# Attention2 of an eight-core decoder kernel: the probabilities are normalised by VectorE behind each reciprocal, and GpSimd keeps the low parts of weights

## The chip, the cores and the metric

The kernel runs as one program on the eight cores of one Trainium2 chip. The cores exchange nothing: each one computes a quarter (64 rows) of the output of one of two batch elements and repeats for itself what it needs of the rest. The time is that of the slowest core, in microseconds (us) of device time, and the number given for a kernel is the median of several runs. Cores 0 to 3 sit on one die, cores 4 to 7 on the other.

Each core has a TensorE (PE, matrix products, with PEld for its weight loads), a VectorE (DVE), a ScalarE (ACT), a GpSimd (POOL), and a SyncE (SP) whose queue issues the transfers (DMA). Each engine works through its own instruction queue in order and waits for others on semaphores.

## The reference, cut to what matters

Four layers, each an attention and a feed-forward block. The change touches layer 2's attention ("attention2"): 32 heads of 128, 8 key/value heads, queries from the normalised x (256 rows), keys and values from the context (512 rows) and x together, 768 in all.

```python
q = rms_norm(q, q_norm_w)
k = rms_norm(k, k_norm_w)
scores = jnp.einsum('bhgqd,bhkd->bhgqk', qg, k) * scale
probs = jax.nn.softmax(scores.astype(jnp.float32), axis=-1).astype(q.dtype)
out = jnp.einsum('bhgqk,bhkd->bhgqd', probs, v)
return out @ Wo
```

The block behind it is a gated feed-forward whose weights come as packed 4-bit numbers with scales (`w1`, `w3`, `w2`); each weight is dequantised on the chip.

## The kernel before, in words

The order of work is written out by hand as one list of steps per block (`attention2_steps` for this one, block 4 in the code). Every engine walks the same list and does its own part of each step, so a step's place in the list is its place in every engine's queue. Counters that are advanced along the list give the values that the semaphores are waited for.

Most products are exact to float32 by splitting: a tile is kept as a high part (`HI`, a rounding copy, made by ACT) and a low part (`LO`, raw minus high, made by DVE or POOL), and PE multiplies high by high, low by high and high by low. `POOL_SHARE` gives the low parts of attention2's output weights (`w_o4`) and of the cross attention's key weights (`w_xk`) wholly to POOL; each comes in two pieces of 128x1024.

Attention2 has 16 units of 128 query rows (4 heads of 64 owned rows make two units), two for each of 8 key/value heads. The loop `for g in range(n_kv)` has one pass for each key/value head: it turns the probabilities of units 2g and 2g+1 (`T`), and beside that makes the scores and exponentials of the next two units and prepares the keys and queries of the ones after. The steps of a pass in their order, with what each does:

- `T` 2g and 2g+1: PE transposes the normalised probabilities (line 1003), ACT copies the high part PT_hi (1307), DVE takes the low part (1352). `QN`: PE sums squares of the queries (967), DVE scales them (1510). `S`: PE makes scores (lines 752 to 754), DVE their maximum (1520) and the bias (1525).
- `X` for both units: ACT exponentials with row sums (1300).
- `DM` (in the passes 5 and 6 here, 1628): DVE multiplies unpacked weights by their scales.
- `R` for both units: DVE takes the reciprocal of the row sum (1530), and POOL multiplies the 128x768 probabilities by it in place (1742). `p_ready` then lets PE turn them, in the next pass.
- `Wo` g-1: PE multiplies by the output weights (1034), DVE adds the result (1558; in pass 1 lines 1554 and 1555).
- `KT` g+2: PE turns keys (933), ACT and DVE write KX4 (1277, 1489). In pass 2 a piece of the value weights' `LO` follows (1496).
- `HI` and `LO` of the output weights g: ACT (1222) and POOL (1695). Then `W`: SP loads output weights g+1 into the same raw buffer once those low parts are done (the wait of line 700).
- `DS` (passes 4 and later, 1619): DVE unpacks 4-bit weights, two `tensor_scalar` operations of 128x1024 from and to SBUF.
- `QT` g+2: PE makes queries (959), ACT QX_hi and squares (1290, 1294), DVE QX_lo (1506). Passes 4 and 5 also have `HI` and `LO` of `w_xk` here, one piece each.
- `PV` g (in passes 6 and 7 `PP`): PE multiplies probabilities and values; the result goes to OX (1314, 1352) or, in `PP`, by a DVE copy to OXP (1562). In pass 5 the loads `PK` 2 (packed weights), `SC` 2 (scales), output weights 7 and `PK` 3 follow on SP. Then `KN` or `V` (keys or values of later heads) on PE.

The last pass, 7, makes no new scores: `T` 14, `Wp` 6 (line 1044, output weights read directly), `T` 15 and so on to `fold4` (1051, 1055). `DS` 2, which needs `PK` 2, stands in pass 6 on DVE ahead of the evacuation of `ck` 0 (KC, line 1636) and of `PP` 6 (OXP), and `Wp` 6 on PE waits for OXP.

Of the kernel before, what the change touches and what calls it, by code (L numbers as in the profile page):

```python
# [24 lines left out]
ALU = mybir.AluOpType  # L25
# [81 lines left out]
def slot_of(load):  # L107
    return load[0]
# [11 lines left out]
def piece(step):  # L120

    _, load, i, n = step
    size = width_of(load) // n

    share = POOL_SHARE.get(array_of(load), 0)
    return i * size, i * size + int(size * share), i * size + size
# [314 lines left out]
def build_program(nc, ins, out, blocks=8):  # L441
    ctx = ExitStack()
    with ctx:
        sems = {}

        def sem(name):
            if name not in sems:
                sems[name] = ctx.enter_context(nc.semaphore(name))
            return sems[name]

        def sb(scope, name, shape, dt=F32):
            return scope.enter_context(nc.sbuf_tensor(name, shape, dt))
# [27 lines left out]
        rinv = sb(ctx, "rinv", [P, 4])  # L480
# [137 lines left out]
        def f32(ap):  # L618
            return ap.bitcast(F32)
# [25 lines left out]
        def probs(block, u):  # L645
            return (prob if block == 2 else prob4)[u % 2]
# [14 lines left out]
        def walk(c, do):  # L661
            for block, steps in enumerate(blocks_of_steps(blocks)):
                for s in steps:
                    do(s, block)
                    c.passed(s)

        block = ctx.enter_context(nc.Block())
# [668 lines left out]
        def _(dve):  # L1336
            c = Counts()
# [9 lines left out]
            ts, tt_, stt = nc.vector.tensor_scalar, nc.vector.tensor_tensor, nc.vector.scalar_tensor_tensor  # L1347
# [10 lines left out]
            def do(step, block):  # L1358
                k = step[0]
# [154 lines left out]
                elif k == "S":  # L1514
                    u = step[1]
# [11 lines left out]
                elif k == "R":  # L1527
                    u = step[1]
                    dve.wait_ge(sem("exp"), c.at("exp"))
                    nc.vector.reciprocal(rinv[:, u % 4:u % 4 + 1], rsum[:, u % 4:u % 4 + 1]).then_inc(sem("rinv"), 1)  # L1530
                elif k == "T":
                    u = step[1]
                    for half in range(2):
# [142 lines left out]
                elif k == "rm":  # L1676
                    for half in range(2):
# [3 lines left out]
                            .then_inc(sem("g_done"), 1)  # L1681

            walk(c, do)
            dve.wait_ge(sem("g_done"), c.at("g_done"))


        @block.gpsimd
        def _(pool):
            c = Counts()

            def hi_part(dst, src):
                return nc.gpsimd.tensor_scalar(dst, src, 1.0, 1.0, ALU.mult, ALU.mult)

            def lo_part(dst, src, hi_):
                return nc.gpsimd.tensor_tensor(dst, src, f32(hi_), ALU.subtract)

            def split(parts, src, own, done):
                hi_part(parts[0], src).then_inc(sem(own), 1)
                split_count[0] += 1
                pool.wait_ge(sem(own), split_count[0])  # L1700
                lo_part(parts[1], src, parts[0]).then_inc(sem(done), 1)

            split_count = [0]

            def do(step, block):
                k = step[0]
                if k == "start":
                    nc.gpsimd.memset(neg_half[:, :], -0.5)
                    nc.gpsimd.memset(ones_bf[:, :], 1.0)
                    nc.gpsimd.memset(ones[:, :], 1.0)  # L1710
                    nc.gpsimd.memset(eps[:, :], 1e-6)
                    nc.gpsimd.memset(ident[:, :], 0.0).then_inc(sem("blank"), 1)
                    pool.wait_ge(sem("blank"), 1)
                    nc.gpsimd.affine_select(out=ident[:, :], in_=ident[:, :], compare_op=ALU.not_equal, fill=1.0, base=0,
                                            pattern=[[-1, P]], channel_multiplier=1).then_inc(sem("const"), 1)
                    pool.wait_ge(sem("const"), 1)
                    for half in (slice(0, OWN), slice(OWN, 2 * OWN)):
                        i_ = nc.gpsimd.tensor_tensor(both[:, half], ident[:, 0:OWN], ident[:, OWN:2 * OWN], ALU.add)
                    i_.then_inc(sem("folds"), 1)
                elif k == "bn":  # L1720
                    tt = step[2]
                    pool.wait_ge(sem("var"), c.at("var", 1))
                    nc.gpsimd.tensor_tensor(rstd[:, tt:tt + 1], var[:, tt:tt + 1], neg_half[:, 0:1], ALU.pow)\  # L1723
                        .then_inc(sem("rstd"), 1)
                elif k == "sums":
                    pool.wait_ge(sem("raised"), 1)
                    pool.wait_ge(sem("cz"), 1)
                    pool.wait_ge(sem("lifted"), 1)
                    nc.gpsimd.tensor_tensor(X[:, 1, :], X[:, 1, :], cz[:, :], ALU.add).then_inc(sem("shifted"), 1)
                elif k == "gate_split":  # L1730
                    pool.wait_ge(sem("dma_gate"), 16)
                    split((gate_w[0][:, :, :], gate_w[1][:, :, :]), gate_raw[:, :, :], "pool", "gate_split")
                elif k == "LO":
                    slot, (at, end, _) = slot_of(step[1]), piece(step)
                    if at < end:
                        pool.wait_ge(sem("hi_" + slot), c.at("hi_" + slot))
                        lo_part(w[slot][1][:, at:end], raw[slot][:, at:end], w[slot][0][:, at:end]).then_inc(sem("lo_" + slot), 1)
                elif k == "R":
                    u = step[1]
                    pool.wait_ge(sem("rinv"), c.at("rinv", 1))  # L1740
                    p = probs(block, u)
                    nc.gpsimd.tensor_scalar(p[:, :], p[:, :], rinv[:, u % 4:u % 4 + 1], 1.0, ALU.mult, ALU.mult)\  # L1742
                        .then_inc(sem("p_ready"), 1)

            walk(c, do)


# [90 lines left out]
```

## Time and profile before

| | before |
|---|---|
| median of 3 runs | 697.84 us (696.48 to 698.46) |
| the profiled execution | 695.71 us |
| its span, slowest core (1) | 693.9 us |
| spans of the eight cores | 680.0 to 693.9 us |
| PE busy | 659.6 us (95%) |
| DVE busy | 447.1 us (64%) |
| ACT busy | 340.2 us (49%) |
| POOL busy | 119.0 us (17%) |
| attention2 on core 1 | about 434 to 628 us |

How to read it: the span runs from the first to the last instruction of a core; the execution's time is somewhat longer. Busy shares are over the whole span, and idle time of an engine costs only where another waits for it. All times below are from the start of the named core's span. In timeline rows the columns are start, duration, engine, line, operation, output and inputs, and in brackets the idle time of the engine just before and what ended it. A row with x2 merges two operations that follow each other; its duration is that of both.

### The profile page before, as it was taken

How to read it: one execution, taken by the hardware profiler on the slowest of the kernel's cores; microseconds unless marked ns; L12 is line 12 of the kernel's file. 1: busy time of each engine (PE TensorE's matmuls, PEld its weight loads, DVE VectorE, ACT ScalarE, POOL GpSimd, SP SyncE). 2: the span in 40 equal slices, each digit the busy share in tenths (PEclk: the TensorE clock that was granted, in tenths of full speed). 3: DMA queues.
4: the chain of work that ended last, by engine and by line, in shares of the span. 5: the costliest groups of instructions: out<-in, count | busy, mean ns of one | idle time of the engine just before them, and what ended most of it. 6: DMA issues, size and time to landing. Idle time of an engine off the chain costs nothing.

```text
span 693.9 us, 10206 instructions; the slowest of 8 cores (680.0 to 693.9 us)
## 1 busy us (share of the span) xinstructions
PE 659.6 (95%) x3846; PEld 552.8 (80%) x3846; DVE 447.1 (64%) x830; ACT 340.2 (49%) x746; POOL 119.0 (17%) x122
## 2 busy tenths in 40 slices
PE   6899899999999999999999999998998999889996
PEld 2599688888888888898886788886887889758763
DVE  5777738777776777677785768324455438667623
ACT  3556527666655566566573344535557447411101
POOL 1100011222212122122221000001331236500000
PEclk9999999999999999999999999999999999999999
DMA  7567401111111111111103343135232455576910
GB/s 216 165 189 209 178 1 62 61 62 61 61 62 61 62 61 61 62 60 63 61 0 122 122 181 123 60 90 215 70 120 115 182 166 199 154 280 205 298 52 8
DMA packets 15632, 79.49 MB, mean 115 GB/s; under 512 B 2336, under 2 KB 2592, under 8 KB 8544
## 3 DMA queue, kind: packets, MB, share of 16 engines
q1 hardware_dynamic: 15584, 78.84, 34.2%
q8 instruction: 31, 0.51, 0.3%
q14 instruction: 17, 0.14, 0.1%
HBM read 78.70 MB, written 0.13 MB: 114 GB/s over the span
## 4 chain that ended last, share of the span: by engine, by line
PE 69%; DVE 12%; DMA 8%; issue 5%; ACT 3%; POOL 2%; SPq 0%; POOLq 0%; ACTq 0%; DVEq 0%
PE banks L752 16%; PE banks L754 15%; PE banks L753 15%; PE banks L1003 6%; PE banks L770 5%; PE banks L959 3%; PE banks L774 2%; DMA scale<-in_scale_w 2%; DMA raw_C<-in_w_k 2%; DMA pk<-in_packed_w 1%; DVE w_A_lo L1496 1%; PE banks L1034 1%; DVE PT_lo L1352 1%; DVE w_B_lo L1496 1%; DMA raw_B<-in_w_v 1%
## 5 line engine op out<-in xcount | busy, mean ns | idle before, releaser
L1742 POOL TENSOR_SCALAR prob<-prob,rinv 128x768 f32<-128x768 f32 x80 | 72.5, 909 | 346.2 <-DVE rinv L1530 346.2
L1307 ACT ACTIVATE PT_hi<-banks 128x384 fp32r<-128x384 f32 x160 | 70.0, 490 | 55.8 <-PE banks L1003 55.5
L1352 DVE TENSOR_TENSOR PT_lo<-banks,PT_hi 128x384 fp32r<-128x384 f32 x160 | 80.9, 546 | 0.7 <-ACT PT_hi L1307 0.7
L1003 PE MATMUL banks<-ident,prob 128*128 128x128 f32 x480 | 66.9, 275 | 5.7 <-DVE PT_lo L1352 4.9
L1003 PEld LDWEIGHTS banks<-ident,prob 128*128 128x128 f32 x480 | 54.0, 140 | 10.2 <-issue 6.1
L1300 ACT ACTIVATE prob<-banks,nbias 128x768 f32<-128x768 f32 x64 | 58.0, 907 | 4.0 <-DVE nbias L1518 3.3
L1518 DVE TENSOR_REDUCE nbias<-banks 128x1 f32<-128x768 f32 x64 | 59.9, 938 | 0.0
L752 PE MATMUL banks<-KX_hi,QX_hi 128*128 128x512 f32 (+1 forms) x160 | 56.0, 350 | 0.0
L753 PE MATMUL banks<-KX_lo,QX_hi 128*128 128x512 f32 (+1 forms) x160 | 54.3, 339 | 0.0
L754 PE MATMUL banks<-KX_hi,QX_lo 128*128 128x512 f32 (+1 forms) x160 | 54.3, 339 | 0.0
L752 PE MATMUL banks<-PT_hi,VX_hi 128*128 128x512 f32 (+1 forms) x144 | 53.2, 369 | 0.0
L754 PE MATMUL banks<-PT_hi,VX_lo 128*128 128x512 f32 (+1 forms) x144 | 51.2, 355 | 0.0
L753 PE MATMUL banks<-PT_lo,VX_hi 128*128 128x512 f32 (+1 forms) x144 | 51.1, 355 | 0.0
L1222 ACT ACTIVATE w_B_hi<-raw_B 128x512 fp32r<-128x512 f32 (+2 forms) x58 | 47.6, 837 | 3.8 <-PE banks L754 3.5
L752 PE MATMUL banks<-H_hi,w_A_hi 128*128 128x256 f32 x168 | 48.5, 289 | 0.8 <-DVE w_A_lo L1496 0.7
L754 PE MATMUL banks<-H_hi,w_A_lo 128*128 128x256 f32 x168 | 47.2, 281 | 0.0
L753 PE MATMUL banks<-H_lo,w_A_hi 128*128 128x256 f32 x168 | 47.1, 281 | 0.0
L1723 POOL TENSOR_TENSOR rstd<-var,neg_half 128x1 f32<-128x1 f32 x13 | 8.3, 637 | 208.9 <-DVE var L1387 208.9
L1222 ACT ACTIVATE w_A_hi<-raw_A 128x512 fp32r<-128x512 f32 (+2 forms) x47 | 36.4, 784 | 15.1 <-PE banks L774 7.5
L1496 DVE TENSOR_TENSOR w_A_lo<-raw_A,w_A_hi 128x512 fp32r<-128x512 f32 (+2 forms) x46 | 39.7, 870 | 6.0 <-ACT w_A_hi L1222 6.0
L1496 DVE TENSOR_TENSOR w_B_lo<-raw_B,w_B_hi 128x512 fp32r<-128x512 f32 (+2 forms) x46 | 39.7, 869 | 4.7 <-ACT w_B_hi L1222 4.7
L1352 DVE TENSOR_TENSOR OX_lo<-banks,OX_hi 128x512 fp32r<-128x512 f32 x16 | 11.1, 691 | 42.7 <-ACT OX_hi L1312 42.7
(292 smaller groups left out, 1602.4 us busy)
## 6 DMA issues: line engine op xcount, KB each, us to landing
raw_B<-in_w_o SPq DMA_DIRECT2D x15, 1024.0 KB, 5.0
raw_A<-in_w_q SPq DMA_DIRECT2D x12, 1024.0 KB, 5.0
scale<-in_scale_w SPq DMA_DIRECT2D x6, 1024.0 KB, 13.0
raw_A<-in_w_ex SPq DMA_DIRECT2D x4, 1024.0 KB, 6.1
raw_B<-in_w_ex SPq DMA_DIRECT2D x4, 1024.0 KB, 6.1
raw_C<-in_w_k SPq DMA_DIRECT2D x3, 1024.0 KB, 10.6
raw_A<-in_w_gu SPq DMA_DIRECT2D x6, 512.0 KB, 3.5
raw_Q<-in_w_q SPq DMA_DIRECT2D x3, 1024.0 KB, 7.6
```

Of the source, the lines that this page charges most:

```text
L752: nc.tensor.matmul(o, a[0], b[0], start=start, stop=False)
L753: nc.tensor.matmul(o, a[0], b[1], start=False, stop=False)
L754: return nc.tensor.matmul(o, a[1], b[0], start=False, stop=stop)
L770: nc.tensor.matmul(o, a[p], b[q], start=i + j == 0, stop=False)
L1003: m = nc.tensor.transpose(t[:, m_ * P:m_ * P + P], probs(block, u)[:, kk:kk + P], ident[:, :])
L1222: copy(w[slot][0][:, at:end], raw[slot][:, at:end], ACT.Copy).then_inc(sem("hi_" + slot), 1)
L1300: copy(probs(block, u)[:, :], S[u % 2], ACT.Exp, bias=nbias[:, u % 4:u % 4 + 1], scale=scale, accum_out=rsum[:, u % 4:u % 4 + 1]).then_inc ...
L1307: copy(turned_probs(block, u, 0, half), src, ACT.Copy).then_inc(sem("hi"), 1)
L1352: tt_(dst, src, f32(hi_), ALU.subtract).then_inc(sem(done), 1)
L1496: tt_(w[slot][1][:, at:end], raw[slot][:, at:end], f32(w[slot][0][:, at:end]), ALU.subtract)\
L1518: nc.vector.reduce_max(nbias[:, u % 4:u % 4 + 1], S[u % 2], AX.X, negate=True).then_inc(sem("bias"), 1)
L1742: nc.gpsimd.tensor_scalar(p[:, :], p[:, :], rinv[:, u % 4:u % 4 + 1], 1.0, ALU.mult, ALU.mult)\
```

## The change

In attention2 alone the multiplication by the reciprocal moves from POOL to DVE. It stands behind each reciprocal in DVE's queue and waits for it on the semaphore `rinv`. Attention1 (block 2) keeps it on POOL. The order of the steps, the loads and all else are unchanged.

```diff
@@ vector engine @@
                     u = step[1]
                     dve.wait_ge(sem("exp"), c.at("exp"))
                     nc.vector.reciprocal(rinv[:, u % 4:u % 4 + 1], rsum[:, u % 4:u % 4 + 1]).then_inc(sem("rinv"), 1)
+                    if block == 4:
+
+                        p = probs(block, u)
+                        dve.wait_ge(sem("rinv"), c.at("rinv", 1))
+                        ts(p[:, :], p[:, :], rinv[:, u % 4:u % 4 + 1], None, ALU.mult).then_inc(sem("p_ready"), 1)
@@ gpsimd engine @@
-                elif k == "R":
+                elif k == "R" and block == 2:
                     u = step[1]
                     pool.wait_ge(sem("rinv"), c.at("rinv", 1))
                     p = probs(block, u)
```

## Rows read from the trace of the kernel before

**Rows 1.** The cores: span and mean granted TensorE clock.
```profile
core 1: 693.9 us, clock 0.989
...
core 5: 689.1 us, clock 0.989
core 6: 690.9 us, clock 0.992
```
**Rows 2.** Core 1, the chain that ended last: start, duration, what.
```profile
588.60 1.79 POOL prob L1742 x2
590.39 5.61 POOL w_B_lo L1695 x2
...
596.48 10.22 DMA pk<-in_packed_w
```
**Rows 3.** Core 1, timeline of POOL in passes 2 to 4.
```profile
536.55 4.84 POOL L1695 TENSOR_TENSOR w_B_lo<-raw_B,w_B_hi 128x1024 fp32r<-128x1024 f32 x2 [1.18 <-ACT w_B_hi L1222]
...
556.59 4.74 POOL L1695 TENSOR_TENSOR w_B_lo<-raw_B,w_B_hi 128x1024 fp32r<-128x1024 f32 x2
...
577.19 5.61 POOL L1695 TENSOR_TENSOR w_B_lo<-raw_B,w_B_hi 128x1024 fp32r<-128x1024 f32 x2
```
**Rows 4.** Core 1, timeline of DVE in passes 1 to 6.
```profile
516.05 0.42 DVE L1506 SCALAR_TENSOR_TENSOR QX_lo<-banks,QX_hi 128x256 fp32r<-128x256 f32 x1 [1.37 <-ACT q_sq L1294]
...
535.56 1.23 DVE L1496 TENSOR_TENSOR w_C_lo<-raw_C,w_C_hi 128x1024 fp32r<-128x1024 f32 x1 [0.28 <-ACT w_C_hi L1222]
...
575.18 0.22 DVE L1530 RECIPROCAL rinv<-rsum 128x1 f32<-128x1 f32 x2 [1.15 <-ACT prob L1300]
575.32 0.67 DVE L1558 TENSOR_TENSOR X<-banks,X 128x512 f32<-128x512 f32 x1
...
576.96 3.61 DVE L1619 TENSOR_SCALAR raw_R<-pk 128x1024 int32<-128x1024 int32 x2
580.49 0.41 DVE L1506 SCALAR_TENSOR_TENSOR QX_lo<-banks,QX_hi 128x256 fp32r<-128x256 f32 x1
...
588.35 0.22 DVE L1530 RECIPROCAL rinv<-rsum 128x1 f32<-128x1 f32 x2
...
593.66 0.41 DVE L1506 SCALAR_TENSOR_TENSOR QX_lo<-banks,QX_hi 128x256 fp32r<-128x256 f32 x1
...
606.82 1.29 DVE L1619 TENSOR_SCALAR raw_A<-pk 128x1024 int32<-128x1024 int32 x2 [4.59 <-DMA pk<-in_packed_w]
```
**Rows 5.** Core 1, timeline of ACT: high parts of the output weights, passes 4 and 5.
```profile
575.98 2.01 ACT L1222 ACTIVATE w_B_hi<-raw_B 128x1024 fp32r<-128x1024 f32 x2
...
588.11 2.00 ACT L1222 ACTIVATE w_B_hi<-raw_B 128x1024 fp32r<-128x1024 f32 x2
```
**Rows 6.** Core 1, timeline of PE in passes 2, 6 and 7.
```profile
527.75 1.26 PE L1003 MATMUL banks<-ident,prob 128*128 128x128 f32 x6 [2.46 <-DVE PT_lo L1352]
...
539.36 0.39 PE L752 MATMUL banks<-w_C_hi,H_hi 128*128 128x512 f32 x1
...
594.22 0.58 PE L967 MATMUL banks<-ones,q_sq 128*128 128x1 f32 x4 [0.73 <-DVE QX_lo L1506]
...
609.43 5.40 PE L1044 MATMUL banks<-raw_B,OXP 128*128 128x512 f32 x8 [4.02 <-DVE OXP L1562]
```
**Rows 7.** Cores 6 and 5, timeline of DVE: the first operation of `DS` 2.
```profile
606.43 0.69 DVE L1619 TENSOR_SCALAR raw_A<-pk 128x1024 int32<-128x1024 int32 x1 [2.83 <-DMA pk<-in_packed_w]
...
604.73 0.69 DVE L1619 TENSOR_SCALAR raw_A<-pk 128x1024 int32<-128x1024 int32 x1 [2.24 <-DMA pk<-in_packed_w]
```
**Rows 8.** Core 6, timeline of PE: the eight matmuls of `Wp` 6.
```profile
609.03 3.70 PE L1044 MATMUL banks<-raw_B,OXP 128*128 128x512 f32 x8 [2.25 <-DVE OXP L1562]
```
**Rows 9.** Core 1, by line: duration ns min/median/max, first and last start.
```profile
L1403 DVE TENSOR_SCALAR xn<-X,mean_var,rstd x11: 536/542/549, 9.0 to 684.8; 128x512 f32<-128x512 f32 x11
...
L1619 DVE TENSOR_SCALAR raw_R<-pk x2: 816/1844/2871, 577.0 to 577.7; 128x1024 int32<-128x1024 int32 x2
```
**Rows 10.** Core 1, one stretch: length, busy of five engines, PEclk, DMA share, GB/s.
```profile
609.00:615.00 6.00, 5.57 (x12) 2.51 (x13) 2.57 (x5) 0.00 (x0) 0.00 (x0) 0.72 0.94 356
```

## The prediction, made before the changed kernel ran

> **What bounds the kernel now.** I read the cores first: the time is that of the slowest of eight, core 1 in this execution, with 6 and 5 close behind [rows 1]. PE is busy nearly all of the span (the table above), so an edit on VectorE (DVE) and GpSimd (POOL) counts only where PE waits. The chain of work that ended last, followed through attention2, passes POOL once: the two normalisations of units 12 and 13 (1.79 us), the low parts of output weights 5 (5.61), then the load of packed weights that SyncE's queue issues once these low parts are done (10.22) [rows 2]. So both engines that the change touches can move the end. I call a pass of the loop in `attention2_steps` stage g, 0 to 7. The timelines of POOL, DVE and ACT, and PE's with its waits [rows 3 to 6] show that PE waits at two places behind DVE: 0.73 us in stage 6 for QX_lo, and 4.02 us in stage 7 for OXP, which stands on DVE behind DS 2, and that behind the load: DVE had then been idle for 4.59. On core 6 these last two waits are 2.25 and 2.83, on core 5 DVE's is 2.24 [rows 7, 8].
>
> **What is removed.** POOL loses 16 operations of 0.91 us, 14.5 in all. In stages 0 to 4 that buys nothing: the next work in its queue, `LO` of the output weights, also needs their high part from ACT. In stage 4 ACT ends the first half at 575.98 + 1.06 = 577.0 [rows 5] and POOL starts at 577.19 [rows 3]: 0.1 us to gain once the semaphore is paid. Only in stage 5 was POOL late: the half is there at 589.2, POOL starts at 590.4 [rows 2], so 1.1 us. SyncE's load waits for these low parts, so it would be issued 1.1 earlier, if nothing ahead slips.
>
> **What is added.** DVE gets 16 multiplications of 128x768, SBUF to SBUF, and a wait on its own reciprocal. No row has that shape here. A `tensor_scalar` with pointer operands on 512 columns takes 0.54 [rows 9], one with immediates on 1024 columns 0.69 [rows 7]; I take 0.62 between them. The bounds are 0.54 and the 0.91 that POOL takes [rows 2]. The wait on an own semaphore has no row of its own; 0 to 0.1, I take 0.04. In a stage the first old follower of the reciprocals, the add of `Wo`, began 0.14 after them (575.18 to 575.32) [rows 4]. Now: 0.15 + 0.04 + 0.62, overlap of 0.07, the same again: 1.48. So +1.34 us a stage (1.2 to 1.9), and queued behind it on DVE are the add of `Wo`, KX_lo, the low parts of C, DS and QX_lo, for which PE waits.
>
> **Where that is hidden.** In stages 0, 1 and 3 DVE idles before QX_lo, least in stage 1: 1.37 [rows 4]; so +1.34 disappears, just. In stage 2 the low part of C would start at 536.6 instead of 535.56 and still leave time before QX_lo (stage 2 has it some 1.3 us after w_C_lo), were it not for the next point.
>
> **The turn taking.** The rows of DS 0 show it: two equal operations take 0.82 and 2.87, and 0.69 elsewhere; POOL's pair beside them takes 5.61 and not 4.74 [rows 3, 7, 9]. The pieces fit only if each holds the other out: DVE's first is done at 577.77 (576.96 + 0.82), POOL's half, issued 577.19, runs from then for 2.24 to 580.01, DVE's second ends 0.56 later, POOL's second 2.24 after that. The one DVE operation with two SBUF inputs that laps over POOL, w_C_lo until 536.8, also makes POOL's pair take 4.84 where it takes 4.74 alone [rows 3, 4]. Operations that read PSUM are not slowed. Advanced Engine Details and Errata of the Trainium skill, section VectorE Performance Modes, says the same in general: the second SBUF port of VectorE is shared with GpSimd, and VectorE instructions in a two-port mode and GpSimd's block each other. The trace agrees (2.87 against 0.69); by that rule alone the new multiplication, also a two-port operation, would be the worst thing to put beside `LO`, against the change. So who comes first decides:
>
> - Stage 4. Multiplications end at 576.8, before POOL starts (577.1). But DS, which before slipped in at 576.96, comes at 578.4, when POOL holds until 579.45. Then in turn: DS 580.0, POOL 582.25, DS 582.8. QX_lo starts at 582.75 instead of 580.49: +2.26. PE had 0.15 to spare there, so PE and all that hangs on it: **+2.1**.
> - Stage 5 (in before's times, on top of the 2.1). Reciprocals start 588.35, ACT's half is ready at 589.2: POOL starts 589.25, the second multiplication 589.28. I take POOL first, by a hair. Then POOL to 591.6, multiplication to 592.1, POOL to 594.35, DS 1 first piece (waiting since 593.8) to 594.9, low part of C to 597.1, DS to 597.7. QX_lo starts 597.6 instead of 593.66: **+3.95**. PE's wait of 0.73 becomes 4.7. After 2.46 us of idle time in stage 2 the transposes took 1.26, after 4.02 us in stage 7 the eight `Wp` matmuls took 5.40, and the granted clock of that stretch is 0.72, so half of it at 1.2 and not 2.4 GHz [rows 6, 10]; core 6 had waited 2.25 and its eight took 3.70 [rows 8]. So it falls in stage 6; of the 1.7 that it costs there, **1.3** reaches DVE through the scores.
> - Stage 6: multiplications **+1.34** before DS 2.
> - Stage 2: DVE's w_C_lo is ready at 536.6, POOL starts 536.55 [rows 3]. If POOL is first, it lasts to 540.0, QX_lo to 540.4, and the next V on PE, started at 539.36 before [rows 6], starts at 540.5: 1.1. If not, nothing. I take **0.5** (0 to 1.1).
>
> **Sum.** DVE reaches DS 2 later by 0.5 + 2.1 + 3.95 + 1.3 + 1.34 = 9.2. Against it stands DVE's idle time before DS 2. Core 6: 9.2 - 2.83 = +6.4, 690.9 to 697.3. Core 5: taking stage 2's full 1.1: 9.8 - 2.24 = +7.6, 689.1 to 696.7. Core 1: 9.2 - 4.59 = +4.6, less 1.7 because PE no longer idles 4.02 before `Wp` and keeps the full clock: 693.9 to 696.8. The load itself isn't the last thing any more: the low parts of weights 5 end at 594.35 + 2.6 against 596.0, so it lands 1 us later, well before DVE comes. After `Wp` PE is busy without a break to the fold, and the loads of scales behind it are issued by DVE's own steps, so the shift stays. Slowest core 697.3, against 693.9: **+3.4 us**, 0.5%. This execution took 695.71, 1.8 beyond its span, and the median of the three runs is 697.84, so I forecast **701.2 us**.
>
> **Rivals.**
> 1. *The second multiplication of stage 5 gets in before POOL.* The distance is 0.03 us on a price known to 0.1, so nothing speaks strongly against it. DVE: multiplication to 589.9, POOL to 592.1, DS to 592.7, POOL to 594.9, DS to 595.5: +1.74 instead of 3.95, and PE would idle 2.5, like the 2.46 of stage 2. Core 6: 0.5 + 2.1 + 1.74 + 0.65 (half the clock's price) + 1.34 - 2.83 = +3.5, 694.4; core 5 693.8. Slowest +0.5: 698.3 (697.5 to 700).
> 2. *No turns, only a slowdown in proportion.* Then DS costs the same 3.6 wherever it lies, and each of stages 4, 5, 6 adds 1.34 at most. Core 1 is hidden by its 4.59 and keeps the clock: 692.2; core 6 gets 4.0 - 2.83, 692.1. Slowest -1.7: 696.1. Against it: 0.82 and 2.87 for two equal pieces.
> 3. *Faster: the chain's POOL link pays.* If DVE's delay stays behind ACT's and DMA's (the multiplications at their low bound, DS in its old slot), the load is issued 1.1 earlier, PE's wait before `Wp` shrinks below 2.25 and 1.7 of half clock goes: 693.9 to 691.1, 695.0 in runs. It decides only if DS starts before POOL's half in stage 4; it misses that by 578.4 against 577.1, so the added 1.34 would have to be under 0.1.
> 4. *Worse:* the clock falls in stage 4 too (2.1 of idle time, against 2.25 that didn't suffice), 1.3 more, and stage 2 costs its whole 1.1: slowest +5.3, 703.1.
>
> The TensorE: Matmul & The Clock Gate page of the Trainium skill, section HAM oscillation, says that waits between groups of matmuls re-throttle PE to half rate each time. The falls after 2.46 and 4.02 agree. [...]
>
> **How the numbers follow.** Forecast 0.48, rival 1 0.20, rival 2 0.12, rival 3 0.10, rival 4 0.10. From 696.0 (rival 2) to 703.5 leaves out rival 3 and what lies beyond rival 4; the likeliest case has 699.5 to 702.5 for itself. A measurement tells 0.3%, or 2.1 us, from no change: faster means under 695.7, slower over 699.9. Faster 0.13 (rival 3 and a little of 2), same 0.32 (rivals 1 and 2, the low end of the forecast), slower 0.55.
>
> **What would show it.** Right: a DVE multiplication of some 0.62 us, 15 times alone and once 2.8 in stage 5; the two pieces of DS 0 at 1.6 and 2.9; QX_lo 2.3 later after the reciprocals in stage 4 and 4 later in stage 5; PE waiting 2 and nearly 5 us for them, with half clock after the second; DVE with no idle time before DS 2; `Wp` at 3.7. Wrong: the first new operation beside POOL taking 0.62 or 0.75 (no turns), or the wait before `Wp` still over 2 us on the slowest core (the load still sets it). The forecast fails most likely at stage 5's order, and next at which core is the slowest.

## The result and the profile after

The changed kernel took 706.35 us (median of four, 702.70 to 725.46), the kernel before 697.9. In some executions, of either kernel, the cores of one die show a lower granted clock and take some per cent longer, as in the 725.46 (four cores at 0.92); ratios, single times and lengths below leave such executions and such cores out. The ratio is 1.0106, 95% interval 1.0065 to 1.0146. Forecast were 701.2 and a range of 696.0 to 703.5: slower is right, and the size was 3.4 us where 8.5 came by the medians and 7.4 by the ratio. The profiled execution took 702.70 us.

The cores, against [rows 1]:
```profile
core 1: 698.9 us, clock 0.977
core 2: 700.9 us, clock 0.974
```
The chain that ended last (core 2; start, duration, what), against [rows 2]:
```profile
580.94 4.45 DVE raw_R L1624 x2
585.38 0.34 DVE QX_lo L1506
...
594.50 0.62 DVE prob L1535
...
595.82 2.08 issue
597.91 0.68 DVE X L1563
...
599.64 3.92 DVE raw_Q L1624 x2
603.56 0.35 DVE QX_lo L1506
...
615.96 0.70 DVE OXP L1567
616.71 3.70 PE banks L1044 x8
```
Before, this stretch ran through POOL and the load of packed weights. Now it lies on DVE, and the "issue" of 2.08, time for which the profile shows nothing that the engine waits for, stands in the middle of a multiplication. DVE's timeline on core 1 shows it, against [rows 4]:
```profile
576.92 0.17 DVE L1530 RECIPROCAL rinv<-rsum 128x1 f32<-128x1 f32 x1 [1.15 <-ACT prob L1300]
577.12 0.62 DVE L1535 TENSOR_SCALAR prob<-prob,rinv 128x768 f32<-128x768 f32 x1
...
580.03 4.53 DVE L1624 TENSOR_SCALAR raw_R<-pk 128x1024 int32<-128x1024 int32 x2
584.48 0.41 DVE L1506 SCALAR_TENSOR_TENSOR QX_lo<-banks,QX_hi 128x256 fp32r<-128x256 f32 x1
...
592.24 0.16 DVE L1530 RECIPROCAL rinv<-rsum 128x1 f32<-128x1 f32 x1
...
593.16 2.75 DVE L1535 TENSOR_SCALAR prob<-prob,rinv 128x768 f32<-128x768 f32 x1
595.83 0.68 DVE L1563 TENSOR_TENSOR X<-banks,X 128x512 f32<-128x512 f32 x1
...
601.40 0.41 DVE L1506 SCALAR_TENSOR_TENSOR QX_lo<-banks,QX_hi 128x256 fp32r<-128x256 f32 x1
```
POOL beside it, against [rows 3]:
```profile
578.85 5.16 POOL L1700 TENSOR_TENSOR w_B_lo<-raw_B,w_B_hi 128x1024 fp32r<-128x1024 f32 x2 [15.86 <-ACT w_B_hi L1222]
...
593.14 5.01 POOL L1700 TENSOR_TENSOR w_B_lo<-raw_B,w_B_hi 128x1024 fp32r<-128x1024 f32 x2 [6.35 <-ACT w_B_hi L1222]
```
A multiplication takes 0.62, and 2.75 where POOL began 0.02 before it (593.14 and 593.16). QX_lo starts 7.56 after the first reciprocal of stage 4 (584.48 - 576.92; before 5.31) and 9.16 after that of stage 5 (5.31 before). PE's waits behind that, against [rows 6]:
```profile
585.04 0.58 PE L967 MATMUL banks<-ones,q_sq 128*128 128x1 f32 x4 [1.91 <-DVE QX_lo L1506]
596.65 0.36 PE L752 MATMUL banks<-PT_hi,VX_hi 128*128 128x256 f32 x1 [2.13 <-DVE X L1563]
601.96 0.58 PE L967 MATMUL banks<-ones,q_sq 128*128 128x1 f32 x4 [0.98 <-DVE QX_lo L1506]
611.44 0.36 PE L752 MATMUL banks<-PT_hi,VX_hi 128*128 128x256 f32 x1 [1.36 <-DVE X L1563]
...
614.62 3.70 PE L1044 MATMUL banks<-raw_B,OXP 128*128 128x512 f32 x8
```
The second and fourth are new and were not forecast: PE waits for the add of `Wo`, which frees a bank of PSUM and which stands behind the multiplications on DVE. The second and third stand where one wait of 4.7 was forecast. The eight `Wp` matmuls take 3.70 and no longer 5.40. Two stretches of core 1 (length, busy of PE, PEld, DVE, ACT, POOL, then PEclk, DMA share, GB/s), against [rows 10]:
```profile
597.00:601.00 4.00, 3.98 (x24) 3.58 (x22) 4.00 (x4) 0.88 (x2) 3.93 (x2) 0.63 0.15 29
...
635.00:658.00 23.00, 23.00 (x193) 23.00 (x194) 18.65 (x27) 1.72 (x3) 0.00 (x0) 0.93 0.80 259
```
Behind the wait of 2.13 the granted clock is 0.63 for 4 us, so most of it at 1.2 and not 2.4 GHz. So PE comes to the third wait later, and it is 0.98 here; on the cores whose clock is still up at that point it is 2.25. The 0.93 at 635 is another thing, taken up under the hardware.

### The profile page after: what moved, and what is told of

Its sections match the earlier page's. It is cut to its first block, busy times and chain, and to the rows that moved or that the text cites. A ratio compares the mean times of both kernels' runs of the same rounds, so it can differ in the third digit from the quotient of the medians.

```text
span 700.9 us, 10205 instructions; the slowest of 8 cores (693.3 to 700.9 us)
## 1 busy us (share of the span) xinstructions
PE 667.4 (95%) x3845; PEld 561.6 (80%) x3846; DVE 460.8 (66%) x846; ACT 339.7 (48%) x746; POOL 104.8 (15%) x106
## 4 chain that ended last, share of the span: by engine, by line
PE 72%; DVE 15%; issue 5%; ACT 4%; DMA 3%; POOL 0%; SPq 0%; POOLq 0%; ACTq 0%; DVEq 0%
PE banks L752 16%; PE banks L754 15%; PE banks L753 15%; PE banks L1003 6%; PE banks L770 5%; PE banks L1092 3%; PE banks L959 3%; PE banks L774 2%; DVE w_A_lo L1496 2%; PE banks L1101 1%; DMA raw_C<-in_w_k 1%; DVE PT_lo L1352 1%; ACT w_A_hi L1222 1%; DVE w_B_lo L1496 1%; DVE w_dn_lo L1496 1%
## 5 line engine op out<-in xcount | busy, mean ns | idle before, releaser
L1747 POOL TENSOR_SCALAR prob<-prob,rinv 128x768 f32<-128x768 f32 x64 | 58.2, 910 | 227.5 <-DVE rinv L1530 227.5
L1003 PE MATMUL banks<-ident,prob 128*128 128x128 f32 x480 | 68.5, 280 | 5.7 <-DVE PT_lo L1352 5.0
L1003 PEld LDWEIGHTS banks<-ident,prob 128*128 128x128 f32 x480 | 55.5, 143 | 10.2 <-issue 6.2
L1700 POOL TENSOR_TENSOR w_B_lo<-raw_B,w_B_hi 128x1024 fp32r<-128x1024 f32 x12 | 29.4, 2469 | 130.5 <-ACT w_B_hi L1222 130.5
```

The costliest lines, as they stand in the source:

```text
L1003: m = nc.tensor.transpose(t[:, m_ * P:m_ * P + P], probs(block, u)[:, kk:kk + P], ident[:, :])
```

## The experiments

For each run I give three lengths from one profiled execution, worked out from starts in the timelines: S4, from the first reciprocal of stage 4 to that of stage 5; S5, from there to that of stage 6; and W, from there to the first matmul of `Wp`. "Tail" is from the first reciprocal of stage 4 to the end of the core's span, as a median over the cores. Of eight of the twelve runs only one execution or none can be set beside the kernel before by its time; they are read by these lengths.

| kernel | S4 | S5 | W | tail |
|---|---|---|---|---|
| before (first profile) | 13.17 | 13.08 | 4.5 to 8.0 | 113.3 |
| before, again | 13.17 | 13.09 | 4.5 to 6.6 | 114.0 |
| changed (first profile) | 15.3 / 16.6 | 16.9 / 18.2 / 19.5 | 5.46 | 123.2 |
| changed, again | 15.3 / 16.6 | 16.9 / 18.2 / 19.5 | 5.46 | 122.2 |
| units 10 to 13 back on POOL (two runs) | 13.17 | 13.08 | 5.45 to 6.4 | 113.9, 113.5 |
| only units 10 to 13 on DVE | 15.3 | 16.9 / 19.4 | 4.1 to 4.5 | 119.5 |
| units 12, 13 back on POOL | 15.3 / 16.6 | 13.09 | 5.5 to 6.4 | 116.9 |
| add of `Wo` first | 15.3 / 16.6 | 19.4 to 19.8 | 4.4 to 4.6 | 122.3 |
| no POOL work in stages 4, 5 | 13.17 | 12.31 | 5.46 | 112.6 |
| before, units 12, 13 on ACT | 13.17 | 15.4 to 15.6 | 4.2 to 4.3 | 114.7 |
| half width | 15.3 / 16.6 | 14.4 to 15.4 | 5.05 | 118.1 |
| changed, pieces of 512 | 13.96 | 14.66 | 5.45 | 115.8 |
| before, pieces of 512 | 13.18 | 12.43 | 5.0 to 6.6 | 114.8 |

In S4 the second value of a pair is from cores where PE's clock fell in that stage; without a fall a length differs by 0.04 at most from core to core. In S5 of the changed kernel the clock fell on every core. Where it fell behind the first of the two waits, the loss went into the second (0.8 to 1.1 us instead of 2.25), and S5 is 16.9, which is what DVE alone makes it: QX_lo starts 9.14 to 9.16 after the reciprocals on all sixteen cores. Where it fell behind the second, S5 is 18.2, or 19.5 where the lower clock lasted twice as long.

**The same two kernels again.**

> The changed kernel once more. From the first reciprocal of stage 4 to that of stage 5 13.2 us in before and 15.3 with the wait of 1.9 us, 16.6 where the clock falls in it; from stage 5 to 6 13.1 in before and 16.9, or 18.2 to 19.5 with a fall. If the granted clock of 0.81 for 8 to 15 us, three times on every core of the profile after, belongs to the program, it is here again and the three stretches are as long as there (21.5 us from GT to D2 in before, 22.2 to 23.9 in after). If it belongs to that execution, GT to D2 is 21.5 on the cores of an undisturbed die and these cores end at 691 to 698.

> The kernel before, once, with a profile on the same chip. 13.2 and 13.1 us for the two stages, 21.5 from GT to D2 on an undisturbed die; a granted clock of 0.81 on it would say that the level has nothing to do with the change.

Measured together: the changed kernel 701.12 us (699.67 to 702.54, four executions), the kernel before 693.73 (median of sixteen), a ratio of 1.0109 (1.0085 to 1.0134). The execution of the kernel before that was profiled took 695.36. Core 6 of the changed kernel, timeline of PE and three stretches:
```profile
582.90 0.58 PE L967 MATMUL banks<-ones,q_sq 128*128 128x1 f32 x4 [1.92 <-DVE QX_lo L1506]
...
595.77 0.36 PE L752 MATMUL banks<-PT_hi,VX_hi 128*128 128x256 f32 x1 [1.81 <-DVE X L1563]
...
601.07 0.86 PE L967 MATMUL banks<-ones,q_sq 128*128 128x1 f32 x4 [2.26 <-DVE QX_lo L1506]
```
```profile
585.00:590.00 5.00, 5.00 (x24) 4.31 (x23) 4.20 (x7) 2.74 (x5) 0.00 (x0) 0.74 0.23 93
...
600.00:605.00 5.00, 3.93 (x17) 3.67 (x18) 3.15 (x7) 0.67 (x3) 0.04 (x1) 0.66 0.96 328
628.00:650.00 22.00, 21.50 (x156) 18.49 (x154) 17.30 (x27) 1.85 (x4) 0.55 (x1) 1.00 0.70 240
```
No core has the granted clock of 0.81 this time, and the ratio is the same: that level is not the loss. The falls behind PE's waits (0.74, 0.66) are a part of it: on this core S4 is 16.6 and S5 18.2.

**Which multiplications cost.**
```
-                    if block == 4:
+                    if block == 4 and (step[1] not in (10, 11, 12, 13)):
...
-                elif k == "R" and block == 2:
+                elif k == "R" and (block == 2 or not (step[1] not in (10, 11, 12, 13))):
```


> The multiplications of units 10 to 13 (stages 4 and 5) go back to POOL, the other twelve stay on DVE. Theory 1 (the loss is made in stages 4 and 5 alone, where DVE and POOL hold each other out): QX_lo starts 5.3 us after the reciprocals in both stages as in before, no wait of PE for the add of Wo, DVE's slack before DS 2 covers stage 6; 698.5 us (697.5 to 700). Theory 2 (each multiplication costs its 0.7 us wherever it stands): three quarters of the loss stay, 704.3 us. Theory 3 (the loss is in the granted clock and in blocks that the edit does not touch, because this program differs): 704 to 706 us with QX_lo early.

> The changed kernel with units 10 to 13 back on POOL, again, to have its time on an undisturbed chip: stages 13.2 and 13.1 us, from the last reciprocals to Wp 5.45 us (DVE is the bound, 1.34 over the 4.1 of a DVE without the multiplications) against 4.5 to 8.0 in before, where the load sets it. The same as before within 0.3%.

> Only the multiplications of units 10 to 13 go to DVE, twelve stay on POOL. Theory 1: the whole loss is there, 705 us (704 to 707), the second multiplication of stage 5 at 2.7 us, QX_lo 7.6 us after the reciprocals in stage 4 and 9.2 in stage 5. Theory 2: a quarter of the loss, 700 us.

> Only the multiplications of units 12 and 13 (stage 5) go back to POOL. Theory 1: stage 4 keeps its 2.3 us, stage 5 is as before, and DVE's slack before DS 2 (2.2 to 4.6 us in before) takes most of it: 700 us (698.5 to 701.5), with PE waiting 1.9 us before the queries of stage 4 and some 0.7 in stage 5. Theory 2: 705.3 us. If stage 4 alone makes the loss: 704 to 706 us.

With four of the sixteen back, S4 and S5 are those of before, and W is 5.45 or more; one execution took 691.60 us, beside 693.15 for before. Twelve multiplications on DVE cost nothing that shows. The four alone give a tail of 119.5: 5.5 of the 8.2 us that all sixteen cost (122.2 less 114.0; the two profiles of before differ by 0.7 in this length). Theory 1 had the place right, but expected the whole loss here. The rest is in stage 6: without units 14 and 15 W is 4.1 to 4.5 and with them 5.46, so their 1.3 us counts once DVE's slack has been used up in stages 4 and 5. What is left is in the clock: in this profile it fell in stage 4 on no core. With two units back, one execution took 695.01, 1.8 above before (693.18), where theory 1 had 2.1 more; S4 is long, S5 that of before, and the tail 2.9 above it.

**Is PE's wait for the add of `Wo` a cost of its own?** In stages 4 to 6 the multiplications are issued behind the add:
```
+                    if block == 4 and u in (10, 11, 12, 13, 14, 15):
+                        late.append((u, c.at("rinv", 1)))
...
                         tt_(acc4, G[c.even("g_full")], acc4, ALU.add).then_inc(sem("g_done"), 1)
+                    while late:
+                        u, at = late.pop(0)
...
```


> As after, but in stages 4 to 6 the add of Wo stands on DVE ahead of the two multiplications. Theory 1a (the time is made by DVE's queue, and the wait of PE for the add of Wo only anticipates the one for QX_lo): PE's 1.8 us behind the add goes and the wait for QX_lo grows by as much; within 1 us of after, 705.5 to 707.5 us. Theory 1b (the wait for the add is a cost of its own): 2 to 3 us faster than after, 703.5 us.

Core 7, timeline of PE, the waits before the queries' sums of stages 4 and 5:
```profile
583.11 0.58 PE L967 MATMUL banks<-ones,q_sq 128*128 128x1 f32 x4 [1.91 <-DVE QX_lo L1507]
...
601.58 0.99 PE L967 MATMUL banks<-ones,q_sq 128*128 128x1 f32 x4 [4.36 <-DVE QX_lo L1507]
```
and that of DVE in stage 5 (first reciprocal at 591.58):
```profile
591.58 0.21 DVE L1531 RECIPROCAL rinv<-rsum 128x1 f32<-128x1 f32 x2
...
592.30 3.27 DVE L1571 TENSOR_SCALAR prob<-prob,rinv 128x768 f32<-128x768 f32 x2
...
601.03 0.41 DVE L1507 SCALAR_TENSOR_TENSOR QX_lo<-banks,QX_hi 128x256 fp32r<-128x256 f32 x1
```
The wait for the add is gone and the one for QX_lo grows to 4.36, since QX_lo itself is no earlier (9.45 after the reciprocals against 9.16). The tail is 122.3, as in the changed kernel: theory 1a. (There is no time to set beside 705.5.) In stage 5 the two waits are one debt, DVE's, paid in one part or in two. In stage 6 it is otherwise: W falls from 5.46 to 4.4 to 4.6 when the add does not stand behind the multiplications; S5, in which the longer fall of the clock follows the one long wait on every core, takes that gain away again.

**Without POOL beside DVE.**
```
                     slot, (at, end, _) = slot_of(step[1]), piece(step)
+                    if step[1] in (("B", "w_o4", 4), ("B", "w_o4", 5), ("C", "w_xk", 0)):
+                        end = min(end, at + 8)
```


> The changed kernel with POOL's low parts of output weights 4 and 5 and of the first context weights cut to 8 columns each (the other columns keep old low parts: work left out), so POOL has nothing to do beside DVE in stages 4 and 5. Theory 1 (DVE and POOL hold each other out, and that is the loss): each multiplication 0.62, DS 1.3, QX_lo 4.5 us after the reciprocals, no wait of PE before the queries; the two stages take 13.2 and 13.1 us as in before, PE waits nowhere for the load, and the slowest core stands at 686 to 692, 8 us below after. Theory 2 (DVE has become the bound with 1.34 us more in each stage whatever POOL does): 14.5 and 14.4 us, 3 us below after.

Core 0, timeline of DVE in stage 5:
```profile
588.86 0.15 DVE L1530 RECIPROCAL rinv<-rsum 128x1 f32<-128x1 f32 x1
...
589.78 0.62 DVE L1535 TENSOR_SCALAR prob<-prob,rinv 128x768 f32<-128x768 f32 x1
...
591.96 1.29 DVE L1624 TENSOR_SCALAR raw_Q<-pk 128x1024 int32<-128x1024 int32 x2
593.16 0.42 DVE L1506 SCALAR_TENSOR_TENSOR QX_lo<-banks,QX_hi 128x256 fp32r<-128x256 f32 x1
```
691.50 us, 0.9979 (0.9962 to 0.9995) of before, with all sixteen multiplications on DVE, but with most of POOL's work of these stages left out; so S4 and S5 tell more than the time. DS takes 1.29 for its two pieces and not 4.0, QX_lo starts 4.30 after the reciprocals, S5 is 12.31. S5 is even below before, whose wait of 0.73 for QX_lo is gone too. What S4 and S5 lose in the changed kernel is made of POOL and DVE holding each other out; theory 2 (14.5 and 14.4) falls.

**Taking the multiplications from POOL without giving them to DVE.**
```
+                    if step[1] == 7:
+                        for u in (12, 13):
+                            act.wait_ge(sem("rinv"), c.at("rinv", u - 13))
+                            p = probs(block, u)
+                            copy(p[:, :], p[:, :], ACT.Copy, scale=rinv[:, u % 4:u % 4 + 1]).then_inc(sem("p_ready"), 1)
```


> The kernel before, but units 12 and 13 (stage 5) are normalised by ACT behind the square of its queries, 0.9 to 1.0 us each; the other fourteen stay on POOL. Neither DVE nor POOL has the work. Theory 3 of the prediction (the chain's POOL link pays): low parts of output weights 5 begin 1.1 us earlier after the reciprocals, the packed weights land 1.1 earlier, PE's wait before Wp shrinks by as much where it is over zero: 0.5 to 1.5 us faster than before. Theory 1: nothing is gained where DVE has no slack left, and ACT's PV operation, now behind two more, makes stage 5 up to 1 us longer: 697 to 699 us against 697.9.

Core 0, timeline of DVE in stage 5:
```profile
581.98 0.22 DVE L1535 RECIPROCAL rinv<-rsum 128x1 f32<-128x1 f32 x2
...
583.75 4.85 DVE L1624 TENSOR_SCALAR raw_Q<-pk 128x1024 int32<-128x1024 int32 x2
588.52 0.41 DVE L1511 SCALAR_TENSOR_TENSOR QX_lo<-banks,QX_hi 128x256 fp32r<-128x256 f32 x1
```
and that of POOL:
```profile
582.88 5.17 POOL L1700 TENSOR_TENSOR w_B_lo<-raw_B,w_B_hi 128x1024 fp32r<-128x1024 f32 x2 [4.07 <-ACT w_B_hi L1222]
```
1.0009 (0.9984 to 1.0033) of before. POOL's link of the chain did pay: W is 4.2 to 4.3 on every core, the load is no longer waited for (theory 3). It was given back: POOL, now 1.1 us earlier after the reciprocals (0.90 where it was 2.0), meets both pieces of DS and not one (4.85 for the two, against 3.61 in [rows 4]), QX_lo starts 6.54 after the reciprocals, PE waits 1.95 for it and its clock falls, on all eight cores; S5 is 15.5. ACT does not enter that path: its multiplications were done at 586.6, two before QX_lo. So the removal alone, which the prediction counted as 1.1 us gained, costs 1.2 us of PE and a fall. Neither theory had this.

**Size, or who comes first?**
```
-                        ts(p[:, :], p[:, :], rinv[:, u % 4:u % 4 + 1], None, ALU.mult).then_inc(sem("p_ready"), 1)
+                        ts(p[:, 0:384], p[:, 0:384], rinv[:, u % 4:u % 4 + 1], None, ALU.mult).then_inc(sem("p_ready"), 1)
```


> The changed kernel with each multiplication cut to 384 of the 768 columns (half the probabilities stay unnormalised: work left out). Theory 1 (who holds whom decides, not the size): an operation takes 0.36 instead of 0.62. In stage 4 the first piece of DS still meets POOL's piece, which begins 1.93 after the reciprocals, so it still ends at 4.9 and QX_lo still starts at 7.56: nothing gained, stage 15.3 or 16.6 us. In stage 5 the second multiplication begins 0.66 after the reciprocals, ahead of POOL at 0.90 (the order of rival 1): 0.36, no hold, QX_lo at 6.6 to 7.0 instead of 9.16, stage 14.4 to 15 us instead of 16.9. In all 2.5 to 4.5 us faster than the changed kernel, 1.004 to 1.007 of before. Theory 2 (cost in proportion to DVE's work): both stages give back 0.54, 0.5 us each.

Core 7, timeline of DVE in stages 4 and 5:
```profile
569.21 0.16 DVE L1530 RECIPROCAL rinv<-rsum 128x1 f32<-128x1 f32 x1 [1.15 <-ACT prob L1300]
...
571.92 4.92 DVE L1624 TENSOR_SCALAR raw_R<-pk 128x1024 int32<-128x1024 int32 x2
576.77 0.41 DVE L1506 SCALAR_TENSOR_TENSOR QX_lo<-banks,QX_hi 128x256 fp32r<-128x256 f32 x1
...
585.79 0.15 DVE L1530 RECIPROCAL rinv<-rsum 128x1 f32<-128x1 f32 x1
...
586.51 0.42 DVE L1535 TENSOR_SCALAR prob<-prob,rinv 128x384 f32<-128x384 f32 x1
...
592.42 0.41 DVE L1506 SCALAR_TENSOR_TENSOR QX_lo<-banks,QX_hi 128x256 fp32r<-128x256 f32 x1
```
In stage 4 QX_lo starts 7.56 after the first reciprocal, to the hundredth as with the full width: DS took the 0.4 us that the multiplications gave back (4.92 against 4.53). In stage 5 the second multiplication slips in at 0.72, ahead of POOL at 0.90, takes 0.42 and not 2.75, and QX_lo starts at 6.63 instead of 9.16. So in stage 4 the size counts for nothing, and in stage 5 it counts for 2.5 us, by the order that it brings about. In stage 6, where nothing is held out, it counts as itself: W is 5.05 and not 5.46. (0.42 for 384 columns and 0.62 for 768: the 0.36 expected was too low.)

**How long is one hold?**
```
-        return split(("B", "w_o4", g), 2)
+        return split(("B", "w_o4", g), 4 if g in (4, 5) else 2)
```


> The changed kernel with the high and low parts of output weights 4 and 5 made in four pieces of 512 columns instead of two of 1024: same columns, POOL's instruction half as long (some 1.2 us). Theory 1a (an instruction of DVE is held out for what is left of one instruction of POOL): the second multiplication of stage 5 takes 1.3 to 1.8 us instead of 2.75, DS's pieces some 1.8 at most, QX_lo 6.2 to 6.8 after the reciprocals in stage 4 and 7.2 to 8 in stage 5, 2 to 4 us faster than the changed kernel. Theory 1b (POOL's whole low part holds the port, however cut): no change, 1.011 of before.

> The kernel before with the same four pieces of 512. Theory 1a: the second piece of DS 0 and DS 1 takes 1.6 to 1.8 us instead of 2.87, QX_lo comes 1 us earlier in stage 5, the wait of 0.73 goes; the packed weights are not earlier. 0 to 1 us faster than before. Theory 1b: as before, or slower by ACT's extra starts.

The changed kernel with pieces of 512, core 7, timeline of DVE in stage 5:
```profile
583.26 1.45 DVE L1535 TENSOR_SCALAR prob<-prob,rinv 128x768 f32<-128x768 f32 x1
...
586.28 3.05 DVE L1624 TENSOR_SCALAR raw_Q<-pk 128x1024 int32<-128x1024 int32 x2
589.25 0.41 DVE L1506 SCALAR_TENSOR_TENSOR QX_lo<-banks,QX_hi 128x256 fp32r<-128x256 f32 x1
```
The hold follows the length of one POOL instruction: 1.45 where it was 2.75, DS 3.05 where it was 4.0. QX_lo comes at 6.2 and 6.9 (7.2 to 8 had been expected in stage 5). PE's clock falls nowhere in the two stages, and 6.4 of the 8.2 us of the tail come back (115.8); one execution took 695.93, 2.8 above the 693.15 of before. The same cut in the kernel before shortens DS to 2.52 and S5 to 12.43, and PE spends it waiting for the load (core 7, timeline of PE, the eight matmuls of `Wp`):
```profile
605.99 5.25 PE L1044 MATMUL banks<-raw_B,OXP 128*128 128x512 f32 x8 [2.32 <-DVE OXP L1562]
```
Core 7 had this wait of 2.32 and part of the eight matmuls at 1.2 GHz. No gain is shown: the tail is 114.8, beside 113.3 and 114.0. The expectation had said that the load would not be earlier; it had not drawn the conclusion. No version here that does the whole work is shown to beat the kernel before.

## Why the prediction was right in direction and short in size

**Right, by its own steps.** The multiplication at 0.62. The turn taking in stage 4: DS, missing its slot, costs QX_lo 2.25 (forecast 2.26), and S4 grows by 2.16 (2.1). The order in stage 5, POOL first by a hair: QX_lo 3.85 later (3.95), S5 3.84 longer where no fall adds to it. That order was the right pick, but luck had its part: 0.02 us decided (593.14 and 593.16), on a price known to 0.1. `Wp` at the full clock, -1.7 on core 1. Stage 2 by its turn taking as well: on cores 5, 6 and 7 of the first profile and on two of the second POOL came first there and PE waited 1.0 to 1.3, on the others not (0.5 was the forecast). Rivals 1 and 2 fell with the half width, the removal of POOL's work and the 2.75. The rule of the Trainium skill (Advanced Engine Details and Errata, section VectorE Performance Modes) that the two engines block each other at the shared port is what the runs show too: 2.75 against 0.62, and 1.45 with POOL's instruction halved.

**Wrong: "it falls in stage 6; of the 1.7 that it costs there, 1.3 reaches DVE".** As the price of one fall this is right (1.25 to 1.3); how many there are and where is not. The wait of 1.91 in stage 4, which I had taken as too short beside the 2.25 that had not sufficed, is followed by a fall on six of eight cores in the first profile, on three in the second, on seven with two units back and on none with only the four on DVE; each adds 1.25 to S4 (15.33 to 16.58). In stage 5 the clock falls behind the first wait on seven of the sixteen cores, earlier than forecast, and that costs nothing (S5 16.9); on the other nine it falls behind the second and adds 1.3 or 2.5. S4 and S5 together exceed 32.3, the 15.33 and 16.9 without a costly fall, by 0 to 3.8: by 1.2 on the median core of the first profile, by 2.5 on that of the second, by 1.9 on the mean of all sixteen, where 1.3 was forecast. That is rival 4, held at 0.10, in kind, and its price of the fall in stage 4 is right; but its 703.1 is still under the 705.3 that the ratio gives. The Trainium skill (TensorE: Matmul & The Clock Gate, section HAM oscillation) tells of a kernel in which waits for a DMA of some 3 to 5 us, between groups of matmuls, brought PE to half rate each time. Here shorter ones did it on some cores, and the same wait of 1.93 left the clock up on others.

**Wrong: "against it stands DVE's idle time before DS 2".** I subtracted the whole 4.59 (2.83 on core 6). W without multiplications is 4.13, not less, though DVE's part of it on core 1 was only 8.00 - 4.59 = 3.41: as DVE catches up, the add of `Wo`, the PV behind it and OXP set the path, PE waits 1.36 for the add, and W is 4.13 + 1.33 = 5.46. So 0.7 us less comes back than forecast, on each core that had been waiting for the load. Here the add, which the prediction lists among the followers and follows no further, does cost. In stage 5 it does not.

**Wrong: the slowest core.** The 3.4 is core 6 of the changed kernel against core 1 of the kernel before, 3.0 less than core 6's own +6.4. It rests on one execution whose slowest core had a W of 8.0 and a `Wp` at low clock: 6.3 us of credit, that only few cores have. On the second chip tails of before spread over 112.5 to 118.7 us and those of the changed kernel over 119.4 to 123.7, so the median tail grew by 8.2 and the worst by 5.0; and the profiled execution of before, with such a core, was a long one there (695.36 against a median of 693.73). The ratio of the runs is nearer to the typical core's loss than to that of the worst. That this is why is argued and not shown: on the first chip the profiled execution of before was shorter than the others (695.71 against 697.9).

With the two mis-sized terms (1.2 and 0.7) the sum for core 6 from stage 4 on becomes 5.9 + 1.9 = +7.8 (6.4 less the 0.5 of stage 2 was forecast), beside the 8.2 of the median tail. Part of that agreement is luck: with the mean of the sixteen cores it is 7.2, and core 6 had a longer W to gain from (6.24) than the median core of the second profile (5.2). What stays open is why a wait of one length brings the clock down on one core and not on the next; no run here varied that alone.

**Not seen as a cost of its own:** that the removal alone is a loss in stage 5 (the run with ACT: QX_lo 1.2 later with nothing added to DVE). The working of stage 5 lets POOL start 1.1 earlier and so holds this inside its 3.95, but the prediction names that start only as a gain.

## What to carry to other kernels

Where two engines hold each other out, price an edit by who starts first and by the length of the other engine's instruction, not by the operation's own: here two operations of 0.62 us cost 2.2 and 3.8 in two stages, their own length in a third and nothing that shows in the rest, and halving them saved nothing in the first of the two. An engine that is relieved starts its next work earlier, so look for what that will collide with. Slack measured on one waiting engine is credit only down to the next path; and a new wait of PE is priced with and without a fall of its clock, on the typical core and not only on the one that ended last.

## What the runs showed of the hardware

- A hold lasts for what is left of one instruction of POOL, not for its run of work: an operation of 0.62 takes 2.75 beside instructions of 1024 columns and 1.45 beside those of 512.
- `tensor_scalar` with a pointer operand, SBUF to SBUF, f32: 0.42 us for 384 columns, 0.62 for 768. ACT takes 1.76 for two such of 768, POOL 1.79 [rows 2].
- A granted clock of 0.81, between the two levels, came for 8 or 15 us at a time, three times on every core of the first profile of the changed kernel, twice in the block ahead of the change; the stretch from 635 to 658 above holds one (0.93 as its mean). In the block behind attention2 the time from the first matmul with `w1` and `w3` (`GT` in the step list) to the first with `w2` (`D2`) was 22.2 to 23.9 us there and 21.54 on every core of the other profiles but four, which had 0.81 for over 90 us (25.71). It is a part of those 702.70 us that the change does not explain.
